# Grouped attention with keys and queries made per head pair, scores on two row halves, and the last shift on GpSimd

### What is the reference?

```python
def _L0_xattn_ref(x, media, media_mask, ln_q_g, ln_q_b, Wq, Wkv, Wo, attn_gate, ...):
    scale = DIM_HEAD ** (-0.5)                      # DIM_HEAD = 64, HEADS = 16
    qn = layernorm(x, ln_q_g, ln_q_b)
    q = qn @ Wq * scale
    k, v = jnp.split(media @ Wkv, 2, axis=-1)
    q, k, v = (split_heads(q), split_heads(k), split_heads(v))
    sim = jnp.einsum('bhid,bhjd->bhij', q, k)
    sim = jnp.where(media_mask[:, None, None, :], sim, neg_inf)
    attn = jax.nn.softmax(sim, axis=-1)
    out = jnp.einsum('bhij,bhjd->bhid', attn, v)
    x = x + jnp.tanh(attn_gate) * (out @ Wo)
    ...                                             # feed-forward part, untouched
```

### Which lines change?

The norm phase no longer multiplies weights; it loads the query and key weights into A, and VectorE scales the query half. In the attention GpSimd splits one pair's weights (384 columns in place of 512), and TensorE makes the pair's keys (4 chunks of 402 columns, into the score buffers) and queries (256 columns). ScalarE and VectorE write the high and low part of each chunk and of the queries. A score tile is six products of 64 rows and 256 columns, head 0 on rows 0 to 63 and head 1 on rows 64 to 127, in place of three of 128 rows and 512 columns; tiles come in pairs over two buffers of two banks each in place of four single ones. ScalarE copies the spread maximum to `m_sb`, all shifts wait for that copy, and GpSimd does the shift of the last three tiles from it. The order on each engine changes as the diff shows. In the diff of the norm phase and the attention, moved semaphores and buffers are left out.

```diff
 class GatedWeights:
     def load(self, sp):
-        sp.dma_start(self.wq[:, :, :], io[f"{name}_wq"]).then_inc(self.loaded, 16)
-        sp.dma_start(self.wk[:, :, :], io[f"{name}_wk"]).then_inc(self.loaded, 16)
+        sp.dma_start(flat_a[:, 0:2 * 8 * P], io[f"{name}_wq"].rearrange("p f c -> p (f c)")).then_inc(self.loaded, 16)
+        sp.dma_start(flat_a[:, 2 * 8 * P:3 * 8 * P], io[f"{name}_wk"]).then_inc(self.loaded, 16)
     def tensor(self, pe):
-        pe.wait_ge(self.loaded, 32)
-        for n, (h0, f) in enumerate(self.groups):
-            if n >= 4:
-                pe.wait_ge(self.copied, n - 3)
-            for i in range(4):
-                ins = pe.matmul(self.prod[n % 4][:, i * C:(i + 1) * C], self.wq[:, h0 + i, f * P:(f + 1) * P],
-                                self.wk[:, h0 + i, :], start=True, stop=True)
-            ins.then_inc(self.made, 1)
+        pass
     def scalar(self, act):
-        for n, (h, f) in enumerate(self.groups):
-            act.wait_ge(self.made, n + 1)
-            act.activation(self.st.A[:, f, h * C:(h + 4) * C], self.prod[n % 4][:, :], ACT.Copy,
-                           scale=self.scale).then_inc(self.copied, 1)
         act.wait_ge(self.wo_loaded, 48)
         ...
     def vector(self, dve):
+        dve.wait_ge(self.loaded, 32)
+        dve.tensor_scalar(flat_a[:, 0:2 * 8 * P], flat_a[:, 0:2 * 8 * P], self.scale, None, ALU.mult)
...
+    PAIRS = [range(k, min(k + 2, KT)) for k in range(0, KT, 2)]
+    NP = len(PAIRS)
+    def pair_place(J, m):
+        return ps_s[(NP * J + m) % 2]
-    FILLS_IN_LOOP = [{2: (0, 0), 5: (0, 1), 8: (0, 2)}, {8: (0, 6)}, {8: (1, 3)}, {}, {8: (2, 3)}, {}, {8: (3, 3)}, {}]
+    FILLS_IN_LOOP = [{1: (0, 0), 2: (0, 1), 4: (0, 2)}, {4: (0, 6)}, {4: (1, 3)}, {}, {4: (2, 3)}, {}, {4: (3, 3)}, {}]
-        ps_s = [ph.ps(f"ps_s{i}", [P, BANK]) for i in range(4)]
+        ps_s = [ph.ps(f"ps_s{i}", [P, HG, BANK]) for i in range(2)]
...
         # GpSimd
+            def shift(J, j):
+                tiles = GROUPS[NG - 1]
+                s = probs[j % 2][:, tiles[0]:tiles[-1] + 1, :]
+                pool.wait_ge(m_copied, J + 1)
+                pool.tensor_tensor(s, s, m_sb[:, :].unsqueeze(1).to_broadcast([P, len(tiles), W]),
+                                   ALU.subtract).then_inc(pool_shifted, 1)
             def slot(b, j, first, last):
+                shift(J, j)
                 if not (last and j == NJ - 1):
-                    pool.wait_ge(g_made, J + 2)
+                    pool.wait_ge(q_made, J + 2)
                 ...
-                    split_a((j + 2) % NJ, done)
+                    split_wqk((j + 2) % NJ, done)
                 ...
                 add_up(J, j, first)
         # TensorE
-            def scores(j, k):
-                out = ps_s[(KT * j + k) % 4][:, :]
-                pe.matmul(out, ctx_hi[:, keys], g_hi[:, :], start=True, stop=False)
-                pe.matmul(out, ctx_hi[:, keys], g_lo[:, :], start=False, stop=False)
-                pe.matmul(out, ctx_lo[:, keys], g_hi[:, :], start=False, stop=True).then_inc(scored, 1)
+            def scores(J, m):
+                out = pair_place(J, m)
+                for k in PAIRS[m]:
+                    keys = slice(k * P, (k + 1) * P)
+                    cols = slice(k % 2 * Q, (k % 2 + 1) * Q)
+                    terms = ((k_hi, q_hi), (k_hi, q_lo), (k_lo, q_hi))
+                    for n, (key, query) in enumerate(terms):
+                        for i in range(HG):
+                            rows = slice(i * width, (i + 1) * width)
+                            ins = pe.matmul(out[:, i, cols], key[rows, keys], query[rows, :], start=(n == 0),
+                                            stop=(n == len(terms) - 1))
+                ins.then_inc(scored, 1)
-            def make_g(b, J, j, heads_of):
-                for i in heads_of:
-                    steps = [(a, x, f) for a, x in ((a_hi, x_hi), (a_hi, x_lo), (a_lo, x_hi)) for f in range(2)]
-                    for n, (a, x, f) in enumerate(steps):
-                        ins = pe.matmul(ps_m[:, i * Q:(i + 1) * Q], a[:, f, i * C:(i + 1) * C], x[:, f, :], ...)
+            def make_k(b, J, j, c):
+                at = slice(c * CHUNK, (c + 1) * CHUNK)
+                out = ps_s[c // 2][:, c % 2, 0:CHUNK]
+                pe.matmul(out, wqk_hi[:, 2, :], ctx_hi[:, at], start=True, stop=False)
+                pe.matmul(out, wqk_hi[:, 2, :], ctx_lo[:, at], start=False, stop=False)
+                pe.matmul(out, wqk_lo[:, 2, :], ctx_hi[:, at], start=False, stop=True).then_inc(k_made, 1)
+            def make_q(b, J, j):
+                steps = [(w, x, f) for w, x in ((wqk_hi, x_hi), (wqk_hi, x_lo), (wqk_lo, x_hi)) for f in range(2)]
+                for n, (w, x, f) in enumerate(steps):
+                    ins = pe.matmul(ps_m[:, 0:Q], w[:, f, :], x[:, f, :], start=(n == 0), stop=(n == len(steps) - 1))
+                ins.then_inc(q_made, 1)
             def slot(b, j, first, last):
-                pe.wait_ge(g_ready, J + 1)
-                for k in range(KT):
-                    if k % 2 == 0 and (started or k > 2):
-                        pe.wait_ge(taken, KT * J + (k - 2 if k < KT - 1 else k - 3))
-                    scores(j, k)
+                pe.wait_ge(k_ready, 4 * (J + 1))
+                pe.wait_ge(q_ready, J + 1)
+                for m in range(NP):
+                    if m >= 2:
+                        pe.wait_ge(taken, KT * J + PAIRS[m - 2][-1] + 1)
+                    scores(J, m)
                 ...
                     pv((j - 1) % NJ, 0)
                 turn_tops(J)
-                ...                         # a fill of v, or half of make_g
+                if not ending:
+                    for c in range(2):
+                        make_k(b + (j + 1) // NJ, J + 1, (j + 1) % NJ, c)
                 spread_tops(J)
-                ...                         # make_g, a fill of v
+                if not ending:
+                    for c in range(2, 4):
+                        make_k(b + (j + 1) // NJ, J + 1, (j + 1) % NJ, c)
+                    make_q(b + (j + 1) // NJ, J + 1, (j + 1) % NJ)
+                ...                         # two fills of v
                 if started:
                     pv((j - 1) % NJ, 1)
         # VectorE
             def slot(b, j, first, last):
                 for k in range(KT):
                     running_max(J, j, k)
+                    if k == 8 and j == NJ - 1 and not last:
+                        context_low(b + 1)
                 if finishing:
                     add(J - 2, b if j >= 2 else b - 1)
                 highest(J)
                 if j == NJ - 1 and not last:
-                    context_low(b + 1)
                     place_bias(b + 1)
+                if not ending:
+                    for c in range(2):
+                        k_low(J + 1, c)
                 shift(J, j, 0)              # now waits for m_copied
                 if not ending:
-                    g_low(J + 1)
+                    for c in range(2, 4):
+                        k_low(J + 1, c)
+                    q_low(J + 1)
                 shift(J, j, 1)
-                shift(J, j, 2)
                 if started:
                     invert(J - 1)
                     normalise(J - 1)
         # ScalarE
             def slot(b, j, first, last):
                 for k in range(KT):
                     take_scores(b, J, j, k)
                     ...
-                if j == NJ - 1 and not last:
-                    context_high(b + 1)
+                    if k == 5 and j == NJ - 1 and not last:
+                        context_high(b + 1)
+                if not ending:
+                    for c in range(2):
+                        k_high(J + 1, c)
+                copy_tops(J)
+                if not ending:
+                    for c in range(2, 4):
+                        k_high(J + 1, c)
+                    q_high(J + 1)
                 if FILLS_BEHIND[j]:
                     take_v(b, FILLS_BEHIND[j][0])
-                if not ending:
-                    g_high(J + 1)
+                exponential(J, j, 0)
                 if FILLS_BEHIND[j]:
                     take_v(b, FILLS_BEHIND[j][1])
-                for n in range(NG):
+                for n in range(1, NG):
                     exponential(J, j, n)    # the last now waits for GpSimd's shift
```

More of the change, by code:

```diff
@@ L156, with __init__ @@
 class GatedWeights:
-    def __init__(self, ph, st, io, name, heads, width, scale, gate):
+    def __init__(self, ph, st, io, name, scale, gate):
         self.st, self.io, self.name, self.scale, self.gate = st, io, name, scale, gate
-        self.wq = ph.sb("wq", [width, heads, D])
-        self.wk = ph.sb("wk", [width, heads, C])
         self.g = ph.sb("g", [P, 2])
-        self.prod = [ph.ps(f"prod{i}", [P, BANK]) for i in range(4)]
         self.loaded = ph.sem("wq_wk_loaded")
@@ L168, in __init__ @@
         self.gate_ready = ph.sem("gate_ready")
```

(93 more changed lines are left out.)

70 lines of the change are left out of this document (38 added, 32 removed).

### Where does the old version spend its time?

How to read it: one execution, slowest core, us unless ns; L and a number is a source line. 1 busy time by engine, 2 the same in 40 slices (tenths; PEclk the granted TensorE clock), 3 DMA queues, 4 the chain that set the end, 5 groups by cost and what they waited for, 6 DMA issues and landing times. The chain is left out here.

```text
span 5285.1 us, 83408 instructions
## 1 busy us (share of the span) xinstructions
PE 4743.3 (90%) x29848; PEld 3522.9 (67%) x29848; DVE 3856.2 (73%) x5212; ACT 3187.4 (60%) x4815; POOL 2611.7 (49%) x1723
## 2 busy tenths in 40 slices
PE   6999999999977899699999969775999999999987
PEld 5777777777756677456666659554777777777766
DVE  5898898889874333567776646335988899898874
ACT  5777777777752445356665620234777777777762
POOL 3777777777751322111111142002777777777761
PEclk9999999999988999799999979997999999999998
DMA  1000000000000000222222200111000000000000
GB/s 53 7 1 7 7 1 7 7 7 1 1 17 16 12 0 0 50 40 44 44 49 41 30 34 0 66 44 37 2 6 7 7 1 7 7 7 1 1 4 29
DMA packets 34995, 92.96 MB, mean 18 GB/s; under 512 B 12896, under 2 KB 22368, under 8 KB 33504
## 3 DMA queue, kind: packets, MB, share of 16 engines
q1 hardware_dynamic: 34656, 88.47, 7.5%
HBM read 55.80 MB, written 2.10 MB: 11 GB/s over the span
## 5 line engine op out<-in xcount | busy, mean ns | idle before, releaser
L736 POOL TENSOR_TENSOR L_attn_sums<-L_attn_sums,L_attn_probs 128x1024 f32<-128x1024 f32 x512 | 1226.5, 2396 | 93.1 <-POOL L_attn_sums L736 70.0
L1010 ACT ACTIVATE L_attn_probs<-L_attn_ps_s,L_attn_bias_now 128x512 f32<-128x512 f32 x1664 | 1103.7, 688 | 122.0 <-PE L_attn_ps_s L773 101.6
L914 DVE TENSOR_TENSOR L_attn_ps_x<-L_attn_probs,L_attn_ps_x 128x512 f32<-128x512 f32 x1408 | 979.0, 695 | 156.5 <-ACT L_attn_probs L1010 112.5
L926 DVE TENSOR_TENSOR L_attn_probs<-L_attn_probs,L_attn_ps_x 128x3072 f32<-128x3072 f32 (+2 forms) x384 | 933.6, 2459 | 86.0 <-PE L_attn_ps_x L822 86.0
L1016 ACT ACTIVATE L_attn_probs<-L_attn_probs 128x3072 f32<-128x3072 f32 (+2 forms) x384 | 775.2, 2052 | 141.5 <-DVE L_attn_probs L926 138.3
L809 PE MATMUL L_attn_ps_u<-L_attn_probs,L_attn_v_sb 128*64 128x256 f32 (+1 forms) x6656 | 776.3, 384 | 0.0
L771 PE MATMUL L_attn_ps_s<-L_attn_g_hi,L_attn_ctx_hi 128*128 128x512 f32 x1664 | 712.7, 428 | 43.8 <-ACT L_attn_probs L1010 40.6
L1536 ACT ACTIVATE L_cross_probsT<-L_cross_ps_st 128x512 f32<-128x512 f32 (+1 forms) x832 | 491.9, 597 | 339.2 <-PE L_cross_ps_st L1280 321.1
L773 PE MATMUL L_attn_ps_s<-L_attn_g_hi,L_attn_ctx_lo 128*128 128x512 f32 x1664 | 665.6, 400 | 0.0
L772 PE MATMUL L_attn_ps_s<-L_attn_g_lo,L_attn_ctx_hi 128*128 128x512 f32 x1664 | 665.0, 400 | 0.0
L1418 DVE TENSOR_REDUCE L_cross_part<-L_cross_ps_s 128x1 f32<-128x804 f32 x512 | 497.3, 992 | 212.5 <-PE L_cross_ps_s L1267 210.0
(11 more groups left out here) (285 smaller groups left out, 9000.5 us busy)
## 6 DMA issues: line engine op xcount, KB each, us to landing
L_cross_kx<-A SPq DMA_DIRECT2D x256, 100.5 KB, 2.8
L_attn_ctx_in<-in_ctxT SPq DMA_DIRECT2D x16, 804.0 KB, 4.3
memory_ctx<-in_ctx SPq DMA_DIRECT2D x8, 832.0 KB, 5.9
Bw<-in_ctxT SPq DMA_DIRECT2D x8, 804.0 KB, 4.6
memory_ctxT<-in_ctxT SPq DMA_DIRECT2D x8, 804.0 KB, 4.3
A<-in_L_mlp_w SPq DMA_DIRECT2D x4, 1024.0 KB, 5.9
X<-in_x SPq DMA_DIRECT2D x1, 2048.0 KB, 8.3
L_norm_wq<-in_L_w_wq SPq DMA_DIRECT2D x2, 1024.0 KB, 7.8
```

Source lines behind the costliest of these rows:

```text
L736: pool.tensor_tensor(both, both, p[:, k:k + 2, :], ALU.add).then_inc(added_up, 1)
L914: dve.tensor_tensor(high[:, :] if k == KT - 1 else ps_x[:, :], tile, ps_x[:, :], ALU.max).then_inc(maxed, 1)
L926: dve.tensor_tensor(s, s, ps_x[:, :].unsqueeze(1).to_broadcast([P, count, W]), ALU.subtract).then_inc(shifted, 1)
L1010: act.activation(probs[j % 2][:, k, :], ps_s[(KT * j + k) % 4][:, :], ACT.Identity, bias=bias_now[:, k:k + 1]).then_inc(taken, 1)
```

### How long did it take before?

| | |
|---|---|
| time, median of 3 runs | 5294.84 us (5290.32 to 5299.3) |
| the profiled execution: span | 5285.1 us |
| PE busy | 4743.3 us (90%), 29848 matmuls |
| PEld busy | 3522.9 us (67%) |
| DVE busy | 3856.2 us (73%) |
| ACT busy | 3187.4 us (60%) |
| POOL busy | 2611.7 us (49%) |
| stretch 120 to 1600 us (first grouped attention): DVE, ACT, POOL busy | 1293.14, 1073.20, 1092.23 of 1480 us |
| granted TensorE clock in that stretch | 0.98 |

### What was predicted before the run?

A ring of VectorE shifts, ScalarE exponentials and score copies, maxima and the turned maximum was taken to bound each attention slot. About +1.4 us a slot made 5295 + 180 - 28, about 5445 us, between 5270 and 5570.

### Did it help?

Run time went up by 2.9%.

The changed kernel takes 5453.12 us (median of 4 runs, 5442.22 to 5461.93) against 5297.07 us for the kernel before (median of 4 runs): 1.0291 times the time before, with a 95% interval of 1.0274 to 1.0308. Its profiled execution has a span of 5446.4 us, 161.3 us more than the 5285.1 us of before.

What follows compares the result with a forecast made beforehand.

Steps and rivals of the forecast that it cites:

- VectorE's sum of work hardly moves and the ring does: Grouped attention: VectorE loses the third shift (about 1.7 us), gains low parts (2.1 + 0.35 us for 683 ns); the ring lengthens.
- the ring: Grouped attention's slot cycle: VectorE shifts, ScalarE exponentials then score copies, maxima, turned maximum, next shift; said to bound the slot.
- the second exponential comes later, leaves a gap that no exponential fills, and the copies start about 1.0 us later: ScalarE, per slot: 1.4 us instead of 0.7 between VectorE's first and second shift delays score copies about 1.0 us.
- A gap that nothing fills: ScalarE, per slot: the late second exponential leaves a gap no exponential fills; copies start about 1.0 us later.
- About 0.9 us ahead of the first shift: Before each first shift: maximum's copy and two low parts, only partly inside VectorE's 0.76 us wait, cost about 0.9 us.
- Overlapping halves save 0.57 us: TensorE scores: if the two heads' half-row products overlap, ScalarE no longer waits for scores, 0.57 us in the slot read.
- GpSimd's shift lands in time: Grouped attention: the third shift, moved from VectorE to GpSimd, should land in time; no separate cost given.
- 28 us from the norm phases: Two norm phases: each loses 14 us of weight products, 28 us less in all.
- The sum: Whole kernel: about +1.4 us a slot, 180 us in all, less 28 us, gives about 5445 us.
- The three terms as written: Per slot: copies about 1.0 us later, about 0.9 us ahead of the first shift, 0.57 us of score waits saved.

### Why was the prediction right, and where it named the wrong wait?

The main cause: TensorE's list of work between the scores of two slots took longer (11.88 us in place of 10.18 us in the slots read), and at its end stand the sums that VectorE's reciprocal needs and the next scores. So VectorE began the next slot's maxima 1.23 us later after its first shift. Another 0.62 us came ahead of the first shift, and faster maxima gave 0.37 us back: a slot of the grouped attention, from one first shift to the next, grew from 22.99 to 24.46 us, 183 us over 126 slots. Behind the first shift it is the order and not the amount of work. With one fill of v moved ahead on TensorE and ScalarE, and VectorE's last low parts of keys and queries moved behind its second shift, nothing left out, the same work took 5282.5 us beside 5300.74 us for the kernel before (0.9988, 0.9965 to 1.0011). The 0.6 us ahead of the first shift stayed in that run; maxima that began 0.19 us earlier and were 0.31 us shorter than before paid for them.

Point by point, with "first maximum" for the time from the start of the first shift to that of the next slot's first maximum:

- **That VectorE's sum of work hardly moves and the ring does** was right. VectorE was busy 3856.2 us before and 3865.3 us after. Putting the 1.65 us of the third shift back on VectorE left the mean slot of the first attention at 24.49 us, as in the changed kernel; it only shortened a wait.
- **The step that named the wrong wait: "the second exponential comes later, leaves a gap that no exponential fills, and the copies start about 1.0 us later".** The score copies did start late, by 0.7 us in one kind of plain slot and 1.1 us in the other. But with VectorE's low parts alone moved behind the second shift (5430.96 us) they started no earlier in plain slots, and waited up to 0.67 us for TensorE's scores. Nor did the copies set when the next maxima begin. What did was VectorE's reciprocal, which waited up to 2.7 us for the sums at the end of TensorE's longer list (92.3 us of such waits per 1000 us, against 7.1 us before). With the sums alone moved forward the time fell from 5453 to 5398 us; with the late second shift alone undone, the first maximum of plain slots stayed at 11.30 and 11.71 us. Only when the list was shortened by moving a fill did the late second shift show: it then held the first maximum at 10.88 us, and undoing it as well brought 10.04 us. The step named a wait that stood behind another. That its price, 1.0 us, is near the 1.23 us measured for the stage is in part luck: the two waits lie about 0.5 us from each other.
- **A gap that nothing fills** was wrong in detail: ScalarE put a copy of v (0.58 us) there, and the wait that was left is 0.24 us.
- **About 0.9 us ahead of the first shift** came out as 0.62 us in the mean and 0.7 us in plain slots. Two causes tie there: with the copy of the maximum and the GpSimd shift taken out, the low parts alone held the first shift just as long, and with only that copy and the GpSimd shift put into the kernel before, the first shift came 0.63 us later.
- **Overlapping halves save 0.57 us** was right in kind, though no run takes them out alone. Pairs of products start every 0.12 us, and the stage of the maxima fell by 0.37 us in the mean. That TensorE's saving buys no more fits as well: 257 us less busy time, and the copies and maxima keep their own pace of about 0.7 us a tile.
- **GpSimd's shift lands in time** was right: it ends 3.6 us after the first shift starts, and the last exponential starts about 5 us later. But it bought nothing. Alone in the kernel before, it cost 0.46 us a slot, since all shifts wait for the copy that feeds it.
- **28 us from the norm phases** was too much: the first attention's work on GpSimd starts 13.5 us earlier, but its first shift only 7.8 us, with the first keys made in between. Ahead of the last attention, from the end of the layer before it to the first shift, it is 11.2 us less. That makes 19 us.
- **The sum** of 1.4 us a slot and 5445 us stands beside 1.45 us and 5453.12 us. The three terms as written, 1.0 + 0.9 - 0.57, make 1.33 us and not 1.4. It came out close because the terms' errors were small, 0.2 to 0.3 us either way, and of opposite sign.

The Trainium skill, page "GPSIMD Engine Reference", section "4.1 Engine selection", advises VectorE for two-input elementwise work, as GpSimd is about twice as slow at it. This case agrees: the shift of three tiles took 3.50 us on GpSimd and 1.75 us on VectorE.

### What carries over to other kernels?

When engines hand work round a ring, price a move by the place that it takes in each engine's list: who waits for the item that now stands later? Follow every input of the next stage, not only the one that was last before; here two waits lay about 0.5 us from each other, and undoing the hidden one alone showed nothing. Before adding work, look for idle time that lies earlier in the list: one fill moved into TensorE's wait for the maximum, and 1.4 us of VectorE's work moved behind the instruction that others waited for, were together worth 171 of the 183 us lost. The fill alone took no time off (5465.66 us) and the low parts alone 22 us, so try such moves together as well as one by one.

### What did the runs show of the hardware?

**Half the TensorE clock behind waits of about 2 us.** With one fill of v moved ahead, TensorE waited 1.9 or 2.3 us for a score buffer in each plain slot. In about every second one products then started 0.21 us apart in place of 0.12 us for some 3 us, and a window of 2.86 us there had a granted clock of 0.65, between the levels of 1.2 and 2.4 GHz. Over both attentions of that run the granted clock fell to 1.2 GHz at 42 of the 48 waits of 2.3 us and at 10 of the 63 of 1.9 us; in the kernel before, at all 14 waits of 2.3 us. The length of the wait alone does not decide it: one slot fell after 1.89 us, and the next one kept its clock after 2.29 us. Nor does a run here change such a wait and nothing else. With the second shift earlier as well the waits were at most 1.5 us in the stretch from 400 to 1400 us, and plain slots kept maxima of 9.4 to 9.5 us. The Trainium skill, page "TensorE: Matmul & The Clock Gate", section "Loop structure matters more than you think", says that copying a result out of PSUM does not break the engine's warmth, in a loop whose next products follow at once. Here TensorE had to wait for such copies, and the clock fell at many of these waits.

**Two 64-row products of 256 columns cost as much time as one of 128 rows.** A pair on the two row halves starts every 0.12 us, and so does a single 128-row product of 256 columns in the fills of v. The Trainium skill, page "TensorEngine Tiling (Array Packing)", section "Gotcha 1: PSUM Pressure", wants row tiles to write to different banks; the change places each head in a bank of its own, and no run here tried one bank.

**Untouched layers vary.** Between the last first shift of the first attention and the first one of the last, most of it in layers that no edit touches, the profiled runs took from 2127.9 to 2187.7 us. That is why the stages of the slots were compared, and not only the times.
